# A depthwise convolution whose scaled taps VectorE adds from PSUM, and level counting written out with three input buffers

**Profile.** How to read it: one execution, slowest core, us unless ns; L and a number is a source line. 1 busy time by engine, 2 the same in 40 slices (tenths; PEclk the granted TensorE clock), 3 DMA queues, 4 the chain that set the end, 5 groups by cost and what they waited for, 6 DMA issues and landing times. The chain is left out here.

```text
span 12747.2 us, 141965 instructions
## 1 busy us (share of the span) xinstructions
PE 10305.9 (81%) x38876; PEld 4240.4 (33%) x38876; DVE 9214.0 (72%) x12854; ACT 7488.6 (59%) x13124; POOL 7244.4 (57%) x6458
## 2 busy tenths in 40 slices
PE   2635888888888888888888888882888877888888
PEld 1312333333333333333333344441344542222222
DVE  7977999999999999999999544446134434444444
ACT  1366666676666666666676444441555555555555
POOL 2305888888888888888888422220222223444445
PEclk9868999999999999999999999996998888999999
DMA  3345555555555455454554111110721114544554
GB/s 140 126 172 173 177 173 174 169 170 174 172 170 173 167 177 170 168 172 172 173 176 168 70 60 46 46 46 22 251 104 51 41 51 96 126 116 115 124 118 115
DMA packets 259274, 1691.75 MB, mean 133 GB/s; under 512 B 38129, under 2 KB 59774, under 8 KB 203134
## 3 DMA queue, kind: packets, MB, share of 16 engines
q1 hardware_dynamic: 254132, 1681.85, 41.1%
q10 hardware_dynamic: 4394, 1.13, 0.0%
HBM read 1440.40 MB, written 216.76 MB: 130 GB/s over the span
## 5 line engine op out<-in xcount | busy, mean ns | idle before, releaser
L1446 POOL TENSOR_TENSOR mb_hC<-mb_state,mb_C 128x448 f32<-128x448 f32 x3584 | 4024.0, 1136 | 813.1 <-DVE mb_state L1267 789.1
L1374 PE MATMUL mb_pY<-mb_hC,ident 128*128 128x448 f32 x7168 | 3266.7, 542 | 0.8 <-POOL mb_hC L1446 0.8
L1267 DVE TENSOR_TENSOR_SCAN mb_state<-mb_dA,mb_state,mb_pB 128x448 f32<-128x448 f32 x2688 | 3037.9, 1135 | 1.0
L1150 ACT ACTIVATE mb_dA<-mb_delta,Aneg 128x448 f32<-128x448 f32 x3136 | 1970.6, 657 | 464.3 <-DVE mb_delta L1242 409.6
L1251 DVE TENSOR_TENSOR mb_pB<-mb_pB,mb_du 128x448 f32<-128x448 f32 x3136 | 1914.3, 610 | 8.7 <-PE mb_pB L1365 7.5
L2521 POOL TENSOR_TENSOR me_t<-me_t,me_y 128x448 f32<-128x448 f32 x896 | 1050.0, 1172 | 1218.3 <-DVE me_y L2510 1218.3
L1365 PE MATMUL mb_pB<-mb_bc,sel_bc 96*128 96x448 bf16 x3136 | 1113.2, 355 | 630.4 <-DVE mb_state L1267 626.4
L2411 ACT ACTIVATE me_hid<-me_pH,moe_b 128x448 f32<-128x448 f32 x1792 | 1034.1, 631 | 912.4 <-PE me_pH L2357 912.0
L1374 PEld LDWEIGHTS mb_pY<-mb_hC,ident 128*128 128x128 f32 x7168 | 1371.0, 191 | 382.1 <-issue 264.2
L2510 DVE SCALAR_TENSOR_TENSOR me_y<-me_pY,moe_b,me_cwide 128x448 f32<-128x448 f32 x896 | 611.6, 683 | 1134.1 <-PE me_pY L2366 1117.6
L2366 PE MATMUL me_pY<-me_hid,moe_w 128*64 128x448 f32 x3584 | 892.2, 576 | 212.3 <-ACT me_hid L2411 149.1
(11 more groups left out here) (473 smaller groups left out, 17043.0 us busy)
## 6 DMA issues: line engine op xcount, KB each, us to landing
mb_C<-mamba_c SPq DMA_DIRECT2D x896, 896.0 KB, 4.5
me_cwide<-expert_weights SPq DMA_DIRECT2D x224, 896.0 KB, 10.3
mb_B<-mamba_c SPq DMA_DIRECT2D x224, 448.0 KB, 3.7
xe_x<-in_x_dram SPq DMA_DIRECT2D x16, 1568.0 KB, 6.5
dw_x<-in_x_dram SPq DMA_DIRECT2D x16, 1568.0 KB, 9.1
h_conv<-dw_h SPq DMA_DIRECT2D x16, 1568.0 KB, 6.1
hs_h<-h_conv SPq DMA_DIRECT2D x16, 1568.0 KB, 8.1
h_pointwise<-pw_h SPq DMA_DIRECT2D x16, 1568.0 KB, 5.1
```

What stands on the lines that cost most here:

```text
L1150: a.activation(dA[:, k % NDA, :], delta[:, g % 2, :], ACT.Exp, scale=S.Aneg[:, n:n + 1]).then_inc(exp_r, 1)
L1267: v.tensor_tensor_scan(h[:, n, :], *terms, h[:, n, CH - 1:CH] if g % NCH > 0 else 0.0, ALU.mult, ALU.add)\
L1374: pe.matmul(pY[:, 0:CH], S.ident[:, :], prod[:, J % NPR, :], start=False, stop=(n == N_ST - 1)).then_inc(y_r, 1)
L1446: g_eng.tensor_tensor(prod[:, J % NPR, :], h[:, n, :], cs[:, n, :], ALU.mult).then_inc(prod_r, 1)
```

**Timings so far.**

| what | value |
|---|---|
| time, median of 3 runs | 12747.61 us (12746.17 to 12761.95) |
| profiled execution: its own time, and its span | 12749.1 us, 12747.2 us |
| VectorE add of `tt` (L729) inside a tile, one | 2006 ns mean of 96 |
| the same add after the last chunk (L733), one | 610 ns mean of 16 |
| one L729 add that began at 320.77 us | 5.47 us |
| the GpSimd addition (L754) that began at 319.85 us | 5.90 us |
| VectorE busy from 400 to 500 us (`depthwise`) | 99.48 us |
| load of one tile in the first `level_sums`, issue to landing | 8.1 us median |
| ScalarE levels of one tile (L812) | 3000 ns mean |

**Task.**

```python
x = _L0_conv_ref(x, L0_conv_dw_w, L0_conv_dw_b, L0_conv_bn1_w, ...)   # the change acts here
...
# inside _L0_conv_ref
h = qconv2d(x, dw_w, dw_b, stride=1, padding=1, groups=Cin)   # depthwise 3x3, 8-bit input and weights, bias
h = relu(range_bn(h, bn1_w, bn1_b))        # range_bn quantizes h again and needs the mean of its levels
h = qconv2d(h, pw_w, None, stride=1, padding=0, groups=1)
h = relu(range_bn(h, bn2_w, bn2_b))
...
def quant_measure(x):                      # min/max = mean over the batch of each sample's min/max
    xf = x.reshape(x.shape[0], -1)
    return quantize_ste(x, xf.min(axis=-1).mean(), xf.max(axis=-1).mean(), 8)
```

**Patch.** In `depthwise`, ScalarE's scaled copy of the taps and the buffer `tt` are gone. VectorE reads `pI` from PSUM, multiplies by the scale and adds `ht` in one instruction. The bias goes into the border table, once. In `level_sums`, the hardware loops are written out, the input has three buffers in place of two, and in the first call ScalarE writes the levels straight into `keep`, so VectorE's copy is gone; the drain after each tile becomes one at the end.

```diff
--- before.py
+++ after.py
@@ -617,6 +617,8 @@
                     r = rows[:, (1 if i == 0 else 0):(2 if i == 2 else 3), max(1 - j, 0):SIDE - max(j - 1, 0)]
                     s.on(v.tensor_scalar(r, r, wd[:, tap:tap + 1], None, ALU.add))
                     s.done(v)
+                s.on(v.tensor_scalar(rows[:, :, :], rows[:, :, :], S.qw[:, 9:10], None, ALU.add))
+                s.done(v)
                 s.on(v.tensor_copy(S.dw_edge[:, 0, :], rows[:, 0, :]))
                 s.on(v.tensor_copy(S.dw_edge[:, 1:SIDE - 1, :],
                                    rows[:, 1:2, :].to_broadcast([P, SIDE - 2, SIDE])))
@@ -633,8 +635,8 @@
 
 
 
-    lev, xp_r, half_r, hs_r, acc, box, t_r, f_r, sum_r, red = (S.count(f"dw_{x}") for x in (
-        "levels", "padded", "two_cols", "three_cols", "taps", "box", "scaled", "rest", "sum", "reduced"))
+    lev, xp_r, half_r, hs_r, acc, box, f_r, sum_r, red = (S.count(f"dw_{x}") for x in (
+        "levels", "padded", "two_cols", "three_cols", "taps", "box", "rest", "sum", "reduced"))
     loaded, stored, border = S.counts("dw_loaded", 2), S.counts("dw_stored", 2), S.count("dw_border")
     NB = 4
     zero, _, scale, box_scale = (S.dw_c[:, n:n + 1] for n in range(4))
@@ -642,7 +644,7 @@
         def sb(name, shape, dt=F32):
             return ctx.enter_context(nc.sbuf_tensor(f"dw_{name}", shape, dt))
 
-        xt, ku, ht, tt = sb("x", [P, 2, HW]), sb("k", [P, HW], U8), sb("h", [P, 2, HW]), sb("scaled", [P, NB, CH])
+        xt, ku, ht = sb("x", [P, 2, HW]), sb("k", [P, HW], U8), sb("h", [P, 2, HW])
         xp, hs = sb("xpad", [P, 2, PADW, PADW], F16), sb("rows", [P, 2, PADW, SIDE], F16)
         pI, pB = ([ctx.enter_context(nc.psum_tensor(f"dw_{x}{n}", [P, 512], F32)) for n in range(NB)] for x in ("pI", "pB"))
 
@@ -696,11 +698,7 @@
                                  scale=S.qx[:, 1:2]).then_inc(lev, 1)
 
                 def finish(t, half, b):
-                    for c in range(NCH):
-                        a.wait_ge(sum_r, two_back(t, c, NB) + 1)
-                        a.wait_ge(acc, NCH * t + c + 2)
-                        a.activation(tt[:, c % NB, :], pI[c % NB][:, 0:CH], ACT.Identity, bias=S.qw[:, 9:10],
-                                     scale=scale).then_inc(t_r, 1)
+                    pass
 
                 pairs(a, prepare, finish)
 
@@ -714,6 +712,12 @@
                         v.wait_ge(hs_r, u)
                     v.tensor_scalar(xp[:, b, 1:SIDE + 1, 1:SIDE + 1], ku[:, :].rearrange("p (i j) -> p i j", i=SIDE),
                                     zero, None, ALU.subtract).then_inc(xp_r, 1)
+
+                def add_taps(t, b, c):
+                    v.wait_ge(acc, NCH * t + c + 2)
+                    v.wait_ge(f_r, NCH * t + c + 2)
+                    v.scalar_tensor_tensor(ht[:, b, cols(c)], pI[c % NB][:, 0:CH], scale, ht[:, b, cols(c)], ALU.mult,
+                                           ALU.add).then_inc(sum_r, 1)
 
                 def finish(t, half, b):
                     v.wait_ge(stored[b], 16 * half + 1)
@@ -724,14 +728,8 @@
                                                S.dw_edge[:, ROWS * c:ROWS * c + ROWS, :].rearrange("p i j -> p (i j)"),
                                                ALU.mult, ALU.add).then_inc(f_r, 1)
                         if c > 0:
-                            v.wait_ge(t_r, NCH * t + c + 1)
-                            v.wait_ge(f_r, NCH * t + c + 1)
-                            v.tensor_tensor(ht[:, b, cols(c - 1)], ht[:, b, cols(c - 1)], tt[:, (c - 1) % NB, :], ALU.add)\
-                                .then_inc(sum_r, 1)
-                    v.wait_ge(t_r, NCH * t + NCH + 1)
-                    v.wait_ge(f_r, NCH * t + NCH + 1)
-                    v.tensor_tensor(ht[:, b, cols(NCH - 1)], ht[:, b, cols(NCH - 1)], tt[:, (NCH - 1) % NB, :], ALU.add)\
-                        .then_inc(sum_r, 1)
+                            add_taps(t, b, c - 1)
+                    add_taps(t, b, NCH - 1)
                     v.wait_ge(sum_r, NCH * t + NCH + 1)
                     v.tensor_reduce(S.ext[:, bass.ds(t, 1)], ht[:, b, :], AX, ALU.max).then_inc(red, 1)
                     v.tensor_reduce(S.ext[:, bass.ds(S.NP + t, 1)], ht[:, b, :], AX, ALU.min, negate=True).then_inc(red, 1)
@@ -766,7 +764,7 @@
                         t = 2 * k + b
                         pe.wait_ge(xp_r, t + 2)
                         for c in range(NCH):
-                            pe.wait_ge(t_r, two_back(t, c, NB) + 1)
+                            pe.wait_ge(sum_r, two_back(t, c, NB) + 1)
                             for tap in range(9):
                                 i, j = tap // 3, tap % 3
                                 mm = pe.matmul(pI[c % NB][:, 0:CH], S.dw_diag[:, tap, :],
@@ -786,47 +784,47 @@
 def level_sums(nc, S, tag, src_pairs, qp, keep):
 
 
-    loaded, free, lev, junk_s = (S.counts(f"{tag}_loaded", 2), S.count(f"{tag}_free"), S.count(f"{tag}_levels"),
-                                 S.count(f"{tag}_summed"))
+    NB = 3
+    lev, summed = S.sem(f"{tag}_levels"), S.sem(f"{tag}_summed")
+    loaded = S.sems(f"{tag}_loaded", NB)
     with ExitStack() as ctx:
-        ht = ctx.enter_context(nc.sbuf_tensor(f"{tag}_h", [P, 2, HW], F32))
-        ku = ctx.enter_context(nc.sbuf_tensor(f"{tag}_k", [P, 2, HW], U8))
+        ht = ctx.enter_context(nc.sbuf_tensor(f"{tag}_h", [P, NB, HW], F32))
         junk = ctx.enter_context(nc.sbuf_tensor(f"{tag}_junk", [P, 2, HW], BF16))
-        start_counts(nc, S)
+        ku = ctx.enter_context(nc.sbuf_tensor(f"{tag}_k", [P, 2, HW], U8)) if keep is None else None
+
+        def levels(t):
+
+            return ku[:, t % 2, :] if keep is None else keep[:, t, :]
+
+        def after(eng, sem, n):
+
+            if n > 0:
+                eng.wait_ge(sem, n)
+
         with nc.Block() as block:
             @block.sync
             def _(sp):
-                with sp.Fori(0, S.NP // 2) as k:
-                    for b in range(2):
-                        sp.wait_ge(free, 2 * k + b + 2)
-                        sp.dma_start(ht[:, b, :], S.pair(src_pairs, 2 * k + b)).then_inc(loaded[b], 16)
+                for t in range(S.NP):
+                    after(sp, lev, t - NB + 1)
+                    sp.dma_start(ht[:, t % NB, :], S.pair(src_pairs, t)).then_inc(loaded[t % NB], 16)
 
             @block.scalar
             def _(a):
-                a.sem_inc(free, 2)
-                with a.Fori(0, S.NP // 2) as k:
-                    for b in range(2):
-                        t = 2 * k + b
-                        a.wait_ge(loaded[b], 16 * k + 17)
-                        a.wait_ge(junk_s, t + 2)
-                        a.activation(ku[:, b, :], ht[:, b, :], ACT.Identity, bias=qp[:, 3:4],
-                                     scale=qp[:, 1:2]).then_inc(lev, 1)
-                        a.wait_ge(lev, t + 2)
-                        a.sem_inc(free, 1)
+                for t in range(S.NP):
+                    if keep is None:
+                        after(a, summed, t - 1)
+                    a.wait_ge(loaded[t % NB], 16 * (t // NB + 1))
+                    a.activation(levels(t), ht[:, t % NB, :], ACT.Identity, bias=qp[:, 3:4], scale=qp[:, 1:2]).then_inc(lev, 1)
 
             @block.vector
             def _(v):
-                v.sem_inc(junk_s, 2)
-                with v.Fori(0, S.NP // 2) as k:
-                    for b in range(2):
-                        t = 2 * k + b
-                        v.wait_ge(lev, t + 2)
-                        v.wait_ge(junk_s, t + 2)
-                        v.tensor_scalar(junk[:, b, :], ku[:, b, :], 1.0, None, ALU.mult, ALU.add,
-                                        accum_out=S.ksum[:, bass.ds(t, 1)])
-                        if keep is not None:
-                            v.tensor_copy(keep[:, bass.ds(t, 1), :].rearrange("p a n -> p (a n)"), ku[:, b, :])
-                        v.drain().then_inc(junk_s, 1)
+                for t in range(S.NP):
+                    v.wait_ge(lev, t + 1)
+                    after(v, summed, t - 1)
+                    v.tensor_scalar(junk[:, t % 2, :], levels(t), 1.0, None, ALU.mult, ALU.add, accum_out=S.ksum[:, t:t + 1])\
+                        .then_inc(summed, 1)
+                v.drain().then_inc(summed, 1)
+                v.wait_ge(summed, S.NP + 1)
 
 
 def pointwise(nc, S, h2_pairs):
```

**Forecast.** VectorE was taken to bound `depthwise`, and load transfers level counting. 12748 less 108 us for `depthwise` and 25 us for level counting gave 12615 us, 8 times in 10 between 12585 and 12660.

**Outcome.** Change in run time: -0.92%.

The changed kernel takes 12633.99 us, the median of 4 runs (12626.15 to 12641.73); the kernel before took 12754.78 us beside it (4 runs, 12746.17 to 12783.89). The ratio is 0.9908, with a 95% interval of 0.9885 to 0.9931: about 121 us less. The profiled execution took 12641.73 us, its span is 12639.9 us.

What follows compares the result with a forecast made beforehand.

Steps and rivals of the forecast that it cites:

- The main cause: In `depthwise`, VectorE (busy 99.48 us of 100) sets the pace; adds with both operands in SBUF cost 12.0 us, new ones 4.7.
- The step that failed in `depthwise`: In `depthwise`, TensorE, four chunks ahead, holds VectorE's 18.2 us back about 1 us: 19.3 per tile, 108 us gained over 16.
- The term that was mis-sized: level counting: In `level_sums`, a third buffer keeps two transfers in flight: 5.5 us per tile becomes 4.7, 25 us over 32 tiles.
- The rival that did not come: In `depthwise`, TensorE's matmuls at the lower clock take 0.388 us each, 32.6 us per tile, 12827 us total; slower: 2%.

**Why the prediction was right in its sum, and where its terms were off.**

The forecast was 12615 us; 12633.99 was measured, and the forecast said faster for the reason that held. Its two terms were each wrong in size, in opposite directions: it took 108 us for `depthwise`, whose stretch of the profile gained 83.3, and 25 us for level counting, which gained 52.9. The two errors, 25 us too much and 28 too little, nearly cancel, and that the sum came out within 19 us is luck to that extent.

**The main cause, as forecast.** VectorE set the pace of `depthwise`, busy 99.48 us of 100, and its add of the scaled taps stood behind GpSimd's additions because both of its operands lay in SBUF: 29 of 96 adds took 4.87 to 5.80 us, and the others 0.61. Moving one operand to PSUM alone, with ScalarE's handoff kept, took the add from a mean of 2.006 to 0.610 us and the launch down by 87 us; leaving the add as it was and cutting GpSimd's additions to 0.28 us took it to 0.615 us. The new add takes 0.674 us, as the forecast read off the box chunk (0.673). The new `depthwise` with the old level counting brought 71 us of the launch, and 83.3 us of its own stretch, from the limits of the input to the limits of the output.

The Trainium skill, page "SBUF — State Buffer", section "Who interferes with whom", says that a VectorE instruction with two SBUF inputs contends with a GpSimd instruction that reads SBUF, that the shared ports are an exclusive lock and the order of issue decides who blocks, and that one with at most one SBUF input, outside the modes that use both ports, stays clear. The traces agree: 5.47 us for an add that began beside a 5.90 us GpSimd addition, and 0.67 us for the PSUM form beside the same addition.

**The step that failed in `depthwise`: how far TensorE holds VectorE back, and in how many tiles.** The forecast took 18.2 us of VectorE work and 1 us of waiting for TensorE, 19.3 us per tile against 26.1 before, and a gain of 6.8 us in each of 16 tiles, 108 us. The stretch gained 83.3. Three things were off.

The work was smaller than the sum of means, because neighbouring instructions overlap: 17.07 us busy in a tile, and 25.73 us, not 26.1, for a tile before.

The wait was larger: VectorE stands 2.4 us of a tile of 19.4, and in some tiles 2.8 of 19.85. The forecast saw that TensorE runs only four chunks ahead, and took for TensorE 18.2 us of matmuls, at the clock that it had before; it did 16.4 us of them in a tile at the full clock, and stood the rest. What the forecast did not see is that the change also moves the moment at which a bank of taps comes back. ScalarE's copy, which it put off the path, had been what gave the bank back early. Now VectorE's add does, and the chunks 0 to 3 of a tile wait for all seven adds of the tile before. With GpSimd's additions cut in both kernels, so that no add is held in either, the change takes a tile from 16.53 to 19.42 us. TensorE's work and its waits for a bank make up both: 16.28 + 0.25 us without the change, 16.38 + 1.96 + 1.07 with it. So the change removes 9.2 us of holding (25.73 to 16.53) and gives back 2.9 to 3.3 of them.

And the gain does not come 16 times. The starts of the tile maxima, from the first to the fifteenth, are 25.72 us apart before and 19.63 after, 14 times 6.1 us, 85 in all. The first tile gained nothing (its maximum began at 228.47 us before and at 229.82 after, though one add had stood 5.80 us in it before), and the last took 16.98 us before and 18.18 after: GpSimd then has no next tile to add for, so no add was held in it.

**The term that was mis-sized: level counting.** The forecast took 0.8 us from each of 32 tile passes, 25 us, from a rate that rises from 297 to some 340 GB/s. The third buffer does keep the transfers running, as the forecast said, but they then run at 426 GB/s, 3.77 us for a tile and not 4.7, so the two calls gained 30.6 and 22.3 us, and 58 us of the launch when this part was changed alone. With two buffers and all else as changed, the calls took 94.3 and 95.3 us in place of 74.4 and 74.2: the third buffer is 41 us of the 53. Another 11 us came in the first call without the third buffer; there VectorE, with its sum and its copy, had been busy 80.06 us of 90. Whether they are due to the missing copy or to the loops and drains was not run apart.

The Trainium skill, page "DMA: Bandwidth & Descriptors", section "Where 436 GB/s comes from", gives 435 GB/s as the ceiling of the path into SBUF; the 426 GB/s of this trace lie just under it. The section also names about 358 GB/s, the rate of an HBM stack divided by its two cores, as what binds transfers between HBM and SBUF; with one core running the trace differs, and the measurement decides: 401 GB/s over the second call, from its first levels to its last.

**The rival that did not come.** The forecast's rival was TensorE at its lower clock, with 32.6 us of matmuls per tile and 12827 us for the launch. The granted clock in `depthwise` rose instead, from 0.83 of full speed to 0.95, and TensorE's busy time with it, from 71.85 to 88.03 us of 100. TensorE had stood 6.6 to 6.7 us at a time in every tile before, waiting for ScalarE's copy; between 288 and 407 us of the changed kernel its longest wait is 1.97 us.

**What stays open.** The stretches gained 135 us and the launches 121. The unchanged last stage varied from 2243.7 to 2278.3 us over eight profiles, and the kernel before was profiled in its shortest, so the 28 us that the profile of the changed kernel has more in later stages need no cause in the change. That they have none was not shown, and one thing speaks against it: in the four kernels with the new `depthwise` that stage took 2264.3 to 2278.3 us, in the four with the old one 2243.7 to 2260.2. It also stays open how much of TensorE's wait of 1.96 us goes back to the wait for all seven adds of the tile before; no kernel was run that waits for each bank by itself.

**What to carry to other kernels.**

When a VectorE operation has a mean of three times that of its twin in another place, look at what GpSimd does in those very microseconds and at where both operands lie; one operand left in PSUM was enough here. Before taking out an evacuation because its engine is off the path, ask who gives the PSUM bank back afterwards and when: the reader that is left may be late, and a wait that is written for whole tiles may make it later. And multiply a gain per tile only by the tiles that have it. For a stage that only streams, the mean rate of the starved stage says little about the rate of a filled one; how long the consumer waits for each load gives a bound on the gain. Here ScalarE waited 2.2 to 2.5 us per tile on average before, and some 0.77 after.

**What the runs showed of the hardware.**

TensorE's granted clock fell after short pauses here. In the changed kernel TensorE stood for 1.96 or 1.97 us before each tile, and in the tiles at the full clock for 1.07 or 1.08 before the fifth chunk as well. In three of the six tiles between 288 and 407 us the clock fell to half soon after TensorE had begun again, for some 3 us, and came back while the engine was working without a pause. Nine matmuls took 3.27 us then in place of 1.90. Windows of 1 us of such a tile (length, busy us of TensorE, its weight loads, VectorE, ScalarE and GpSimd, granted clock, DMA share, GB/s):

```profile
328.00:329.00 1.00, 1.00 (x6) 0.44 (x5) 1.00 (x1) 0.00 (x0) 0.00 (x0) 0.83 0.47 201
329.00:330.00 1.00, 1.00 (x4) 0.44 (x3) 1.00 (x1) 0.00 (x0) 0.00 (x0) 0.50 0.95 401
330.00:331.00 1.00, 1.00 (x4) 0.38 (x3) 1.00 (x1) 0.00 (x0) 0.00 (x0) 0.50 0.98 401
...
333.00:334.00 1.00, 1.00 (x7) 0.52 (x6) 1.00 (x1) 0.00 (x0) 0.00 (x0) 1.00 0.96 351
```

0.50 is 1.2 GHz, 1.00 is 2.4 GHz. Those tiles have a mean clock of 0.91 and take 19.84 us, the others 1.00 and 19.43. That is only 0.4 us each, though TensorE works 1.5 us longer in them (17.88 in place of 16.38), as its wait before the fifth chunk is gone. With the taps put back into PSUM by ScalarE TensorE stood 1.84 and 1.01 us in each tile, the clock stayed at 1.00 throughout 300 to 460 us, and a tile took 19.23 us. Why it fell in the one kernel and not in the other is not shown.

The load rate was unexpected too: 1.6 MB transfers from HBM, three buffers deep, ran at 423 and 426 GB/s in the middle of the two calls, and the same transfers with two buffers at 311 and 317. Each is met by a consumer of 3.00 us a tile.
